# Products with v ahead of the score matmuls in each chunk of a two-layer causal attention kernel

**Profiler page.** One profiled execution on the slowest core, in us unless ns is written; L12 is line 12 of the kernel. 1 busy time (PEld: TensorE's weight loads), 2 busy tenths in 40 slices (PEclk: granted clock), 3 DMA queues, 4 the chain that ended last, 5 costly groups with the idle time before them and its releaser, 6 DMA issues. The chain is left out here.

```text
span 840.5 us, 17458 instructions
## 1 busy us (share of the span) xinstructions
PE 704.4 (84%) x6128; PEld 354.0 (42%) x6128; DVE 342.7 (41%) x906; ACT 628.5 (75%) x663; POOL 393.2 (47%) x559
## 2 busy tenths in 40 slices
PE   1788668889999999999999988889888439999941
PEld 0444323333333433333433333333333138999941
DVE  4799700013423523432342365122112116666648
ACT  1322469999999899999999999999999415556511
POOL 2245533334324323433343235777778405666645
PEclk9999969999999999999999999999999859999966
DMA  7044234434346235434413422354231175323237
GB/s 185 0 150 162 114 144 136 141 130 128 95 158 209 81 127 152 136 100 154 145 58 108 142 87 70 115 162 150 92 122 63 34 210 158 92 79 92 65 105 196
DMA packets 74478, 101.81 MB, mean 121 GB/s; under 512 B 10385, under 2 KB 49042, under 8 KB 74272
## 3 DMA queue, kind: packets, MB, share of 16 engines
q1 hardware_dynamic: 68176, 90.48, 35.0%
q0 software_dynamic: 4352, 8.53, 3.0%
q10 hardware_dynamic: 1872, 1.79, 0.9%
HBM read 59.06 MB, written 42.22 MB: 121 GB/s over the span
## 5 line engine op out<-in xcount | busy, mean ns | idle before, releaser
L1259 ACT ACTIVATE probs_a<-psum 128x1536 f32<-128x1536 f32 x384 | 524.8, 1570 | 23.7 <-PE psum L1446 23.5
L1200 POOL TENSOR_SCALAR_AFFINE_SELECT probs_a<-probs_a 128x512 f32<-128x512 f32 (+1 forms) x320 | 168.1, 550 | 283.7 <-ACT probs_a L1259 283.7
L1446 PE MATMUL psum<-q_op,k_op 32*128 32x512 f32 (+3 forms) x1536 | 187.3, 411 | 50.2 <-ACT probs_a L1259 40.1
L1463 PE MATMUL psum<-probs_a,v_hi 128*32 128x512 f32 (+3 forms) x2048 | 225.1, 523 | 1.8 <-POOL probs_a L1200 1.2
L1446 PEld LDWEIGHTS psum<-q_op,k_op 32*128 32x128 f32 x1536 | 94.5, 184 | 217.3 <-ACT probs_a L1259 168.8
L1282 DVE COPY ctx_out_a<-psum 128x512 f32<-128x512 f32 x32 | 22.1, 692 | 248.2 <-PE psum L1463 248.2
L1990 POOL DMA_INDIRECT y<-y_e,xs_e x72 | 74.3, 1032 | 65.9 <-ACT y_e L2019 35.2
L1463 PE MATMUL psum<-probs_a,v_lo 128*32 128x512 f32 (+3 forms) x1024 | 89.7, 445 | 0.5 <-DVE ctx_out_a L1282 0.2
L2067 PE MATMUL psum<-xsT_e,w_up_e 128*128 128x128 f32 x576 | 80.7, 284 | 1.6 <-ACT xsT_e L2006 1.4
L2067 PEld LDWEIGHTS psum<-xsT_e,w_up_e 128*128 128x128 f32 x576 | 71.5, 195 | 6.0 <-ACT xsT_e L2006 2.2
L1463 PEld LDWEIGHTS psum<-probs_a,v_hi 128*32 128x32 f32 x2048 | 47.1, 108 | 57.7 <-issue 38.7
(11 more groups left out here) (178 smaller groups left out, 656.1 us busy)
## 6 DMA issues: line engine op xcount, KB each, us to landing
q_op<-q_parts SPq DMA_DIRECT2D x64, 256.0 KB
k_op<-k_parts SPq DMA_DIRECT2D x128, 128.0 KB
slots<-empty_row SPq DMA_DIRECT2D x12, 396.0 KB, 3.3
xs_e<-slots SPq DMA_DIRECT2D x18, 264.0 KB, 2.9
ctx<-ctx_out_a SPq DMA_DIRECT2D x128, 36.0 KB
q_parts<-parts_q_f SPq DMA_DIRECT2D x8, 512.0 KB, 3.4
k_parts<-parts_k_f SPq DMA_DIRECT2D x8, 512.0 KB, 2.8
q_parts<-parts_q_a SPq DMA_DIRECT2D x16, 256.0 KB, 2.9
```

What stands on the lines that cost most here:

```text
L1200: ins = nc.gpsimd.affine_select(out=v, in_=v, compare_op=ALU.is_ge, fill=0.0, base=0, pattern=[[0, n], [1, P]], channel_multiplier=-1)
L1259: nc.scalar.activation(probs[:, at:at + EXP_BANKS], ps_s[n % SBUFS], ACT.Exp, scale=scale[n // (B * GC)]).then_inc(exp_done, 1)
L1446: ins = nc.tensor.matmul(ps_s[n % SBUFS][:, i, col:col + w], head(k_op[(bb * HG + g) % OPS], j, kt * P, P), head(q_op[(bb * HG + g) % OPS] ...
L1463: ins = nc.tensor.matmul(ps_o[32 * j:32 * j + 32, q0 - half * CH:q0 - half * CH + w], v[:, kt, j, :], probs[:, (G * s + j) % SLOTS, col:co ...
```

**Starting point.**

- median of 3 runs: 844.03 us (841.29 to 844.19)
- profiled execution: 842.46 us, span 840.5 us
- TensorE matmul busy: 704.4 us, 84%
- ScalarE busy: 628.5 us, 75%
- GpSimd busy: 393.2 us, 47%
- VectorE busy: 342.7 us, 41%
- masks, L1200, 320 instructions: 168.1 us, mean 550 ns
- score matmuls L1446, idle before: 50.2 us
- products L1463, idle before (v_hi / v_lo): 1.8 / 0.5 us

**Task.**

```python
attn = jnp.einsum('bqhd,bkhd->bhqk', q, k) * scale
attn = jnp.where(causal[None, None], attn, -jnp.inf)
attn = jax.nn.softmax(attn, axis=-1)
out = jnp.einsum('bhqk,bkhd->bqhd', attn, v).reshape(B, T, C)
x = x + s * g          # s: attention, projected; g: silu(feed-forward branch)
```

**Patch.** On TensorE the products that are due in a chunk are issued ahead of that chunk's scores. Which chunk they are due in stays as it is, and so do all waits and the programs of the other engines. In a row, TensorE's order was scores(n), products(n), middle(n), scores(n+1), products(n+1); it becomes products(n), scores(n), middle(n), products(n+1), scores(n+1).

```diff
             for n in range(CHUNKS_ALL + LAG):
+                for s in PRODUCTS_AT[n]:
+                    product(s)
                 if n < CHUNKS_ALL:
                     scores(n)
-                for s in PRODUCTS_AT[n]:
-                    product(s)
                 middle_tasks(n)
```

**Effect.** The kernel now needs 5.4% more time.

The change makes the kernel slower: 887.68 us (884.84 to 890.92, 4 runs) against 843.07 us of the kernel before beside it. The ratio is 1.0541, with a 95% interval of 1.0507 to 1.0576. The profiled execution took 890.92 us, with a span of 888.9 us; it is the slowest of the four, 3.2 us above their median, and its mean granted TensorE clock was 0.947, that of the other three 0.955 or 0.956.

The account below looks back on a forecast made before the run. ScalarE's exponentials were taken to bound the attention stage, TensorE close behind. Stalls of about 1.0 us in each of 32 groups, 33 us, less some 6 us for middle tasks, gave +27 us: 871 us, range 855 to 888 us.

Parts of the forecast that it names:

- The bound and the mechanism: Attention stage: ScalarE bounds, TensorE close behind; the product right behind scores(n) needs the mask of chunk n-2, just released.
- The masks' start (0.15 us after the exponential) and length (1.22 and 1.49 us): GpSimd's masks: start 0.15 us after the exponential ends, take 1.22 us in steps 2 and 6, 1.48 us in step 4.
- the product behind a single mask instruction: Steps 0 and 8, with one mask instruction: the chain was said to fit, so no stall was counted.
- the size of the stall: ScalarE idle in each group: 0.83 us from masks plus some 0.2 us from delayed products, about 1.0 us.
- 6 us for middle tasks: Attention groups: some 6 us taken off because in half of the passes middle tasks fall into the wait.
- 0.19, 0.19 and 0.45 us for the masks of steps 6, 2 and 4: ScalarE's stalls per group: chains of 2.93 us, or 3.19 us in step 4, against 2.74 us for two exponentials.
- 0.2 us in all for the products behind them: Per group: products behind, delayed by a TensorE that has waited, should add some 0.2 us.
- Two exponentials were set at 2.74 us: ScalarE: the time two exponentials give for the chain of mask, product and next scores, at 1.37 us a chunk.
- the forecast's own terms: Chain per step: 0.15 us to mask start, mask 1.22 or 1.48 us, product 1.00 us, next scores 0.56 us.
- Between two runs of scores TensorE does the same amount of work as before: TensorE in attention: the new order removes no work between runs of scores; only the product's deadline moves.

**Why the direction was right and the size too small.**

**Main cause.** The change gives each product one exponential less between the end of its chunk's exponential and the moment TensorE comes to it, and GpSimd's causal mask has to fit into that time. It does not, so TensorE waits for the mask with the next scores behind it, and ScalarE, which sets the time, runs out of scores. With masks the new order costs 44.6 us (843.07 to 887.68 us); with the masks and their waits left out of both kernels it gains 5.3 us (840.37 to 835.08 us). That pair is what shows the cause.

The deadline may be written in two ways. Attention runs in 32 groups of four heads, 12 exponentials each; in fourteen of them (1 to 4 and 22 to 31) TensorE has no small "middle" tasks beside scores and products. A group has nine steps of four score blocks, and each step has one product. With products ahead of the scores but due a chunk later, these fourteen took exactly their old 225.7 us; in the old order with products due a chunk earlier they took 256.1 us, where the change takes 258.0 us, and the kernel 897.1 us. In these groups the two runs give TensorE the same row of instructions as the kernel before and as the change, so they confirm that only the row counts; they do not test place and deadline apart.

**The bound and the mechanism** were read rightly: ScalarE nearly full, TensorE close behind, the mask of the same chunk as the new last wait, worst where a step wraps around the ring and needs four mask instructions. The masks' start (0.15 us after the exponential) and length (1.22 and 1.49 us) came out as forecast. One thing was wrong in it without much cost: the product behind a single mask instruction was said to have its mask in time, but that of a group's first step waited 0.28 or 0.29 us in the groups without middle tasks.

**The step that failed is the size of the stall.** The forecast was about 1.0 us a group, 33 us for 32 groups, less 6 us for middle tasks, +27 us. Measured were +44.6 us, so the direction was right and the size not. 887.7 us lies at the edge of the range of 855 to 888 us; by the ratio, 1.0541 times the 844.03 us known at first, it is 889.7 us and outside. The forecast sum gives the fourteen groups without middle tasks 14 us and the other eighteen 13 us; in the profiled executions they lost 32.3 us and 16.3 us. So the miss is in the fourteen, at 2.3 us a group instead of 1.0. One of them late in the kernel after, at full clock, from ScalarE's timeline:

```profile
631.88 4.22 ACT L1259 ACTIVATE probs_a<-psum 128x1536 f32<-128x1536 f32 x3 [0.57 <-PE psum L1446]
636.32 8.34 ACT L1259 ACTIVATE probs_a<-psum 128x1536 f32<-128x1536 f32 x6 [0.22 <-PE psum L1446]
645.28 4.13 ACT L1259 ACTIVATE probs_a<-psum 128x1536 f32<-128x1536 f32 x3 [0.62 <-PE psum L1446]
649.99 1.45 ACT L1259 ACTIVATE probs_a<-psum 128x1536 f32<-128x1536 f32 x1 [0.57 <-PE psum L1446]
```

An undisturbed exponential is worth 16.09 / 12 = 1.34 us. The three stretches are therefore 4.44 - 4.02 = 0.42 us (step 6), 8.96 - 8.05 = 0.91 us (steps 8, 0 and 2) and 4.71 - 4.02 = 0.69 us (step 4) too long, 2.02 us in sum. The forecast had 0.19, 0.19 and 0.45 us for the masks of steps 6, 2 and 4, and 0.2 us in all for the products behind them. What the sum lacked:

- The step from the mask's end to the product's start, 0.14 us (199.06 to 199.20 us), was left at zero, though the same kind of step from exponential to mask had been counted. The trace has 0.14 us here and 0.14 or 0.15 us at the other such waits of this kernel. The Trainium skill says in Perfetto Trace Analysis, Per-engine timelines, that a semaphore becomes visible to the other engines only after the end that the profiler reports; the trace agrees with it, by these 0.14 us.
- Two exponentials were set at 2.74 us by their mean busy time; back to back they cost 2.68 us, and one that has to wait is 1.45 us long in the records instead of 1.34 us. ScalarE loses that overlap with each stall. With 0.14 us more and 2.68 us for the two exponentials the forecast's own terms become 0.39, 0.39 and 0.65 us, an estimate, against 0.42 us measured at step 6 and 0.69 us at step 4. They and the 0.2 us make 1.6 us a group; the one group of 190.3 to 207.7 us, with full clock and no sends, lost 1.68 us (17.46 us instead of 15.78).
- GpSimd's indirect row sends of the last nine groups stand between masks. They do no harm where the mask has slack: with the old deadline these groups took 16.1 us, as others without them. In the group above such a send ends at 642.33 us, where the mask of step 2 starts. Earlier, the send in these rows of the kernel after holds the mask of step 8 back until 618.91 us, though its exponential had ended before 618.17 us, and the product with it:

```profile
617.93 0.97 POOL L1209 DMA_INDIRECT slots<-row_a  x1 [0.30 <-issue]
...
618.17 2.88 ACT L1259 ACTIVATE probs_a<-psum 128x1536 f32<-128x1536 f32 x2 [0.22 <-PE psum L1446]
618.91 0.66 POOL L1200 TENSOR_SCALAR_AFFINE_SELECT probs_a<-probs_a 128x512 f32<-128x512 f32 x1
...
619.71 1.07 PE L1463 MATMUL psum<-probs_a,v_hi 128*32 128x512 f32 x8 [0.17 <-ACT probs_a L1259]
```

  In the run with matmuls of zero weights in the mask waits, and so at full clock, groups 1 to 4 lost 1.5 us each and groups 25 to 31 1.9 us. That puts the sends at about 0.4 us a group, an estimate; no run took them away. A group can lose as much without them: group 22, which has none, lost 1.9 us in that run too, and its mask of step 2 took 1.76 us instead of 1.22.
- TensorE's clock had been left out. The windows of the kernel after (length, then busy us of PE, PEld, DVE, ACT and POOL, PEclk, DMA share and GB/s) show it fall after a wait for the mask of step 4:

```profile
142.00:143.00 1.00, 0.08 (x4) 0.11 (x8) 0.00 (x0) 1.00 (x2) 1.00 (x4) 0.95 0.00 0
143.00:144.00 1.00, 1.00 (x12) 0.57 (x16) 0.00 (x0) 0.91 (x1) 0.49 (x2) 0.50 0.00 0
144.00:145.00 1.00, 1.00 (x12) 0.22 (x4) 0.00 (x0) 0.00 (x0) 0.00 (x0) 0.50 0.00 0
145.00:146.00 1.00, 1.00 (x8) 0.48 (x12) 0.00 (x0) 0.37 (x1) 0.00 (x0) 0.50 0.00 0
146.00:147.00 1.00, 1.00 (x11) 0.12 (x3) 0.00 (x0) 1.00 (x1) 0.00 (x0) 0.84 0.00 0
```

  TensorE idles for 1.14 us, the granted clock goes to 0.50, which is 1.2 of 2.4 GHz, for over 3 us, and ScalarE stands still for 1.72 us where it would have been 0.57. That happened five times in the groups without middle tasks in this profile, and not after every such wait. This profile is of the slowest execution, with a mean granted clock of 0.947 against 0.955 or 0.956 in the three others, so it may show more of it than the median had. With matmuls of zero weights filling the waits of steps 4 and 6 in those groups the kernel took 882.7 us and the clock stayed at 1.00: 5.0 us for the clock and the quicker start of the product together (0.06 us after the mask instead of 0.14 us). The Trainium skill names the same two clocks and ties the lower one to an idle TensorE in TensorE: Matmul & The Clock Gate, Part 1; the two levels agree with this trace.

**A second step was wrong and hid part of this.** "Between two runs of scores TensorE does the same amount of work as before" holds for products alone. The middle tasks of chunk n now share the interval with the products of chunk n+1, so some of them stand in the interval that has no product. With masks and waits left out of both, the groups with middle tasks took 262.9 us in the new order and 269.7 us in the old (groups 5 to 19), which is where its gain of 5.3 us lies. That, and the middle tasks that fill the mask waits, are the reading of why the fifteen groups 5 to 19 lost only 0.7 us each, 10.4 us in all; how the two share it no run shows.

**What was not forecast at all** is a single event at the router. The first product of group 21 waited 1.9 us for the evacuation of the accumulator, which stands behind the router's softmax in VectorE's program, and the granted clock was 0.50 from 508 to 515 us. Groups 20 and 21 lost 5.0 us. In the run with matmuls of zero weights the same wait was there at full clock, and group 21 took 16.9 us instead of 19.7 us, so 2.8 us of the 5.0 us are the clock's. That run has no such matmul there; why its clock stayed full is open.

**Left open:** how the clock and the quicker start share the 5.0 us of the medians, what the sends cost, which was read from the trace alone, and how the middle tasks' two effects divide.

**What to carry to other kernels.**

Swapping two blocks of an in-order engine's program inside a loop shortens the deadline of one of them by a whole iteration, though it seems to move less than one. Before such a swap, add up for each wait of the moved block the chain from the event that releases both (here exponential, mask, product, next scores), with the hand-over between engines at each link, and compare it with the time the bounding engine needs for the same number of pieces. If the aim is to level the load of TensorE, move the small tasks (here beside the product-free interval, 5.3 us without masks) and leave the product its slack. That is advice and not a result: no run moved the middle tasks so with the masks in place. The nearest one kept the products' deadline and VectorE's program and put the middle tasks a product's time earlier, and it took 852.8 us, some 10 us more than before, as TensorE waited 5.0 us for VectorE to read out their predecessors.

**What the runs showed of the hardware.**

- An idle stretch of only 1.14 us in a TensorE that is otherwise busy can be followed by more than 3 us at half clock, but is not always: the same wait, ending at 199.20 us, was not. In the windows of the kernel before, the granted clock was 1.00 from 130 to 666 us.
- A product started 0.14 us after its mask had ended when TensorE had been idle, and 0.06 us after it when matmuls of zero weights had kept it at work until then.
- The exponentials overlap at their ends: one that follows a stall has a record of 1.45 us, while in a full queue twelve of them take 16.09 us, 1.34 us each.
